# Value rows of a two-layer graph network set 400 words apart instead of 386

## What was changed

Each row of vhi, vlo, linhi and linlo gets 400 words (1600 bytes) instead of 386 (1544 bytes). The matmuls name the 386 words they want, since a row is now longer than that. The tiles grow, and those allocated behind them move; the copies, the flat views and the memsets are written as before.

```diff
     DX = D + 2
+
+    DROW = -(-DX // 16) * 16
...
-        vhi = sb("vhi", [P, 2 * NT, DX], F32R)
-        vlo = sb("vlo", [P, 2 * NT, DX], F32R)
+        vhi = sb("vhi", [P, 2 * NT, DROW], F32R)
+        vlo = sb("vlo", [P, 2 * NT, DROW], F32R)
...
-        linhi = sb("linhi", [P, NT, DX], F32R)
-        linlo = sb("linlo", [P, NT, DX], F32R)
+        linhi = sb("linhi", [P, NT, DROW], F32R)
+        linlo = sb("linlo", [P, NT, DROW], F32R)
...
-                        split_product(dst[:, 0:DX], [(athi[:, a, cols], atlo[:, a, cols], vhi[:, v, :], vlo[:, v, :])
+                        split_product(dst[:, 0:DX], [(athi[:, a, cols], atlo[:, a, cols], vhi[:, v, 0:DX], vlo[:, v, 0:DX])
...
-                        split_product(dst[:, 0:DX], [(athi[:, j, cols], atlo[:, j, cols], linhi[:, j, :], linlo[:, j, :])
+                        split_product(dst[:, 0:DX], [(athi[:, j, cols], atlo[:, j, cols], linhi[:, j, 0:DX], linlo[:, j, 0:DX])
```

## The computation

```python
# softmax layers (two)
u = einsum('bid,bjd->bij', h, h) / sqrt(384)
delta = softmax(u) * adj
attn = delta / (delta.sum(-1, keepdims=True) + 1e-10)
hl, hs, hr = h @ wl.T + b_l, h @ ws.T + b_s, h @ wr.T + b_r
ctx = (attn * upper) @ hl + diag(attn) * hs + (attn * lower) @ hr
h = relu(layernorm(ctx) * g + beta)
# exponential layers (two)
u = where_upper_or_diag(h @ (h @ W_left.T).T) + where_lower(h @ (h @ W_right.T).T)   # over sqrt(384)
e = exp(u) * adj
ctx = (e / (e.sum(-1) + 1e-10)) @ (h @ W_lin.T + b_lin)
h = relu(layernorm(ctx) * a + b)
```

## Where the time went without the edit

| | |
|---|---|
| median of 3 runs | 2550.09 us (2550.07 to 2550.48) |
| the profiled execution: its own time, its span | 2550.22 us, 2548.5 us |
| TensorE matmul busy, share of the span | 2498.9 us, 98% |
| VectorE, ScalarE, GpSimd busy | 1754.0, 1096.0, 1048.3 us |
| granted TensorE clock, mean | 0.995 |
| chain of waits: TensorE, VectorE | 74%, 15% |

### Its profile

How to read it: one execution, slowest core, us unless ns; L and a number is a source line. 1 busy time by engine, 2 the same in 40 slices (tenths; PEclk the granted TensorE clock), 3 DMA queues, 4 the chain that set the end, 5 groups by cost and what they waited for, 6 DMA issues and landing times.

```text
span 2548.5 us, 39534 instructions
## 1 busy us (share of the span) xinstructions
PE 2498.9 (98%) x14496; PEld 2381.1 (93%) x14496; DVE 1754.0 (69%) x4620; ACT 1096.0 (43%) x2093; POOL 1048.3 (41%) x1174
## 2 busy tenths in 40 slices
PE   7999999999999999999999999999999999999997
PEld 6998999999999999999999999999999999999897
DVE  4786577865768567785577856778567785677756
ACT  4443444444444434434443344434444443444443
POOL 3245541354314543245431555225452253523444
PEclk9999999999999999999999999999999999999999
DMA  6202141111311212121221212212123021331110
GB/s 218 94 13 106 71 151 66 72 57 51 134 66 72 75 65 101 66 90 60 83 89 57 91 60 102 90 37 90 60 102 107 20 91 59 111 108 37 39 59 26
DMA packets 80912, 200.48 MB, mean 79 GB/s; under 512 B 6480, under 2 KB 39760, under 8 KB 80720
## 3 DMA queue, kind: packets, MB, share of 16 engines
q1 hardware_dynamic: 80720, 197.95, 22.6%
HBM read 171.19 MB, written 26.74 MB: 78 GB/s over the span
## 4 chain that ended last, share of the span: by engine, by line
PE 74%; DVE 15%; ACT 4%; POOL 4%; issue 2%; DVEq 0%; ACTq 0%; POOLq 0%
PE bank L518 70%; PE bank L562 3%; DVE n L1017 2%; DVE n L1014 2%; DVE stats L1028 2%; DVE n L1010 1%; ACT n L684 1%; DVE xstats L812 1%; DVE e L913 1%; ACT n L690 1%; DVE x L863 1%; DVE vlo L798 1%; ACT e L695 1%; POOL hs L1102 1%; PE bank L619 1%
## 5 line engine op out<-in xcount | busy, mean ns | idle before, releaser
L518 PE MATMUL bank<-whi,hThi 128*128 128x384 f32 x1536 | 520.9, 339 | 5.1 <-ACT e L695 2.9
L518 PE MATMUL bank<-wlo,hThi 128*128 128x384 f32 x1536 | 517.6, 337 | 0.0
L518 PE MATMUL bank<-whi,hTlo 128*128 128x384 f32 x1536 | 517.5, 337 | 0.0
L1119 POOL TENSOR_TENSOR hTlo<-hTf,hThi 128x512 fp32r<-128x512 f32 x192 | 249.5, 1307 | 318.4 <-ACT hTf L733 311.7
L518 PEld LDWEIGHTS bank<-whi,hThi 128*128 128x128 f32 x1536 | 289.7, 189 | 7.4 <-issue 3.6
L518 PEld LDWEIGHTS bank<-wlo,hThi 128*128 128x128 f32 x1536 | 289.9, 189 | 1.4
L518 PEld LDWEIGHTS bank<-whi,hTlo 128*128 128x128 f32 x1536 | 289.6, 189 | 0.0
L737 ACT ACTIVATE vhi<-bank 128x512 fp32r<-128x512 f32 x192 | 113.1, 595 | 385.6 <-PE bank L518 385.6
L518 PE MATMUL bank<-vhi,hThi 128*128 128x256 f32 (+1 forms) x768 | 240.3, 313 | 5.5 <-issue 5.5
L518 PE MATMUL bank<-vhi,hTlo 128*128 128x256 f32 (+1 forms) x768 | 237.2, 309 | 0.0
L518 PE MATMUL bank<-vlo,hThi 128*128 128x256 f32 (+1 forms) x768 | 237.0, 309 | 0.0
(11 more groups left out here) (133 smaller groups left out, 6081.0 us busy)
## 6 DMA issues: line engine op xcount, KB each, us to landing
whi<-w_kept SPq DMA_DIRECT2D x84, 576.0 KB, 3.9
wlo<-w_kept SPq DMA_DIRECT2D x84, 576.0 KB, 4.9
adjT<-in_adj_t_dram SPq DMA_DIRECT2D x16, 1024.0 KB, 7.4
adj<-in_adj_dram SPq DMA_DIRECT2D x16, 1024.0 KB, 9.5
xin<-in_x_dram SPq DMA_DIRECT2D x32, 384.0 KB, 3.2
out_dram<-x SPq DMA_DIRECT2D x32, 384.0 KB, 2.9
w_kept<-whi SPq DMA_DIRECT2D x12, 576.0 KB, 5.6
w_kept<-wlo SPq DMA_DIRECT2D x12, 576.0 KB, 6.3
```

The source lines that it names most:

```text
L518: ins = pe.matmul(dst, a, c, start=(k == 0), stop=(k == total - 1))
L1119: pool.tensor_tensor(htlo[b][:, c, :], htf[:, relu_done.index[(b, l, c)] % HRING, :], hthi[b][:, c, :].bitcast(F32), ALU.subtract).then_in ...
```

## Measured

About level: a run takes 0.27% more time than it did.

The changed kernel takes 2556.42 us (median of 11 runs, 2555.77 to 2557.28) against 2550.07 us before (11 runs, 2548.69 to 2550.49): a ratio of 1.0027, 95% interval 1.0019 to 1.0035. It is slower by 6.35 us. The two profiled spans, 2548.5 and 2554.8 us, differ by 6.3 us, so the profile holds the loss.

A forecast was written before the change was run, and what follows sets the result against it. The prediction took TensorE, busy for 98% of the span, to bound the kernel. Its sum was 2550.1 - 1.1 = 2549.0 us, the gain from aligned value and linear rows, with a range of 2544.5 to 2551.5 us.

The forecast's parts named there:

- That TensorE sets the end: Whole kernel: TensorE bounds it, busy for 98% of the span, hardly waiting for the writers of the value rows.
- faster or slower copies into the value tiles would not show: Copies into vhi, vlo, linhi, linlo: no effect on time; the only listed wait is 0.2 us behind the vlo subtraction.
- What moves is the address at which a row begins, and only matmuls that stream these rows can turn that into time: Instructions, counts and sizes stay; only 3456 matmuls over vhi, vlo, linhi and linlo, 386 columns each, could change the time.
- The sum: Forecast total for the kernel: 2550.1 - 1.1 = 2549.0 us, no change by the bound of 0.2%.
- The estimate for the value rows themselves: Matmuls over value and linear rows: alignment gives back at most 5.9 us, 0.23% of the time; about 1 us counted.
- a fifth of at most 5.9 us: Share of the unexplained rest over value and linear rows counted as gain from alignment: about 1 us.
- The 1.3 and 2.2 ns: Unexplained rest per matmul over value and linear tiles, against 175.0 ns for 386 columns; 5.9 us in all.
- rows at a tile's start are no quicker than the others: Value and linear rows: given as a reason that the unexplained rest, at most 5.9 us, need not be alignment.
- The way to slower that was named: New spacing and shifted later tiles bring read-write conflicts: 2 ns on each of 3456 matmuls, 6.9 us, 2557.0 us; slower 0.05.

## Afterwards

### Why the prediction was wrong

The measured time, 2556.42 us, is 6.35 us above the 2550.07 us before; no change was forecast, 2549.0 us with a range of 2544.5 to 2551.5 us. For the 1.4 us that the range left above the old time, the prediction gave no reason.

The main cause is outside the tensors that the change is about. The four value tiles grow, every tile behind them starts 1344 bytes later, and the weight tiles go from 96 to 160 bytes past a multiple of 256. The 4608 matmuls that stream weight rows then follow one another at 175.8 instead of 173.8 ns, and all their distances together are 7.6 us longer. Two runs show it from both sides: the kernel before, its value tiles untouched and its weight tiles moved to an offset of 160 by unused bytes, took 2556.50 us (the tiles behind moved by 128 bytes there, which cost nothing in a run with the weights at 192, 2550.00 us), and the changed kernel with its weight tiles put back to an offset of 96 took 2550.67 us.

Point by point:

- That TensorE sets the end was right: its waits came to 32.1 us in all against 32.8 us before, and its busy time grew by 6.7 us where the span grew by 6.3 us. That faster or slower copies into the value tiles would not show was not put to the test: the copies kept their durations (548 ns for the subtraction into vlo, before and after).
- "What moves is the address at which a row begins, and only matmuls that stream these rows can turn that into time" is the step that failed. Addresses of all later tiles move too, among them those of the weights, which TensorE streams more often than the value rows: 4608 matmuls against 3456. The sum had no term for them, and they cost 7.6 us.
- The estimate for the value rows themselves was a gain of about 1 us (1.1 in the sum), a fifth of at most 5.9 us. Their distances came out 0.6 us shorter in all, and 0.9 us in each of the other two kernels with 400 words (0.1 to 0.6 us longer in the four with 386 words and moved weights), so the size was about right; but the fifth was a guess, and that it came so near is luck. The gain does not reach the time: with the weights back at 96 the kernel with 400 words took 2550.67 us, no less than before. The 1.3 and 2.2 ns by which value rows followed one another more slowly than weight rows, scaled to 386 columns, were thus in the main not a cost that rows on multiples of 64 bytes take away.
- One reading behind that guess was wrong for the linear tiles: that rows at a tile's start are no quicker than the others. In the trace of before, matmuls over the first row of the linear tiles followed one another at 175.1 ns, those over the other three rows at 179.1, 178.0 and 177.1 ns (distances of 250 ns and more left out). With 400 words the four rows stand at 176.8, 177.8, 176.2 and 177.5 ns: the first has become slower, two others quicker. In this order of work the first row also opens each sum, so the trace does not tell its address from its place.
- The way to slower that was named, the spacing "which also shifts every tile placed behind" with 2 ns on each matmul and 2557.0 us, had the right size, by luck, and half of the right cause, the shift. It laid the 2 ns on the matmuls over value rows, and for the reason of conflicts between reads and writes. The loss is as large where VectorE, ScalarE and GpSimd are mostly idle (174.1 to 176.5 ns), and stretches of weight matmuls with a DMA share of 0.03 and of 0.39 took the same 17.40 us, so conflict with either is not what this trace shows. It was given a chance of 5%, too little: where the later tiles would come to lie was not worked out.
- The trace of before could have warned. In it, 512-column matmuls followed one another at 228.0 ns where the stationary piece came from hThi, 128 bytes past a multiple of 256, and at 233.2 ns where it came from the weights, 96 past: an effect of address was there before the change, in tiles that the diff does not name.

The Trainium skill, page "SBUF — State Buffer", section "Operand start alignment", says of its rule on start addresses that it is about legality and not speed, and that the runs behind it timed nothing. No run here bears on the legality. On speed, operands of type float32r in this kernel, at starts that differ in their remainder by 256, gave distances that differ by up to 3.2 ns where the weights stream and up to 7.5 ns where they are stationary.

What stays open is why. That the time goes with the offset within 256 bytes is shown at five offsets, three of them with either spacing. No run tells whether the address alone counts or its distance from the other operand: hThi and hTlo stood at an offset of 128 in every kernel. And at 160 the offset is not the whole of it: there most of the long stretches of weight matmuls are slow and those of 27 are not, as the last section shows.

### What to carry to other kernels

Enlarging a tile moves every tile allocated behind it, so a change of padding has to be judged by the new addresses of all tiles that the bounding engine reads, the most-read first; here that was the weights. To test a padding alone, put unused bytes behind it so that later tiles keep their old remainder by 256, or allocate the changed tiles last. When TensorE is busy for 98% of the span, compare distances between starts, not durations: 0.3 us more per hundred weight matmuls in the long stretches made the loss here, and the mean duration showed it only as 338 instead of 337 ns.

### What the runs showed of the hardware that was not expected

The pace of a run of matmuls comes in steps rather than as a smooth function of the address. Each kernel has 32 stretches of 99 matmuls over weight rows (means here leave out distances of 250 ns and more). In the kernel before all 32 ran at 173.3 to 173.9 ns; with the weights at an offset of 224 all 32 ran at 176.6 or 176.7 ns; in the changed kernel, at 160, 30 ran at 176.7, one at 176.2 and one at 173.3 ns; with the weights alone moved to 160, six ran at 173.3, one at 175.9 and 25 at 176.7 ns. At 160 both the quicker and the slower pace thus occur.

Single distances show what the steps are: repeating patterns. In the long stretch from 705.19 us of the kernel before, distances settle after a dozen matmuls to 173, 173, 174 ns over and over. In the stretch from 706.40 us of the changed kernel they repeat 178, 175, 180, 174 ns, with 177 or 175 now and then, from the second distance to the end, whatever the other engines do meanwhile. The 32 stretches of 27 matmuls, which stand in the exponential layers, alternate between 175 and 171 or 172 ns in the same kernel at the same offset, and ran at 173.4 or 173.5 ns, quicker than the 173.8 to 174.2 ns before. Here is one, first and last matmul; its 26 distances take 4.51 us:

```profile
2526.50 0.34 PE L520 MATMUL bank<-whi,hThi 128*128 128x384 f32 x1
...
2531.01 0.34 PE L520 MATMUL bank<-whi,hTlo 128*128 128x384 f32 x1
```

So at 160 more than one pattern is possible, and the stretches at 176.7 ns hold theirs from their start to their end; what chooses the pattern, no run shows. At 224 the stretches of 27 were slow too, 176.5 to 176.7 ns.

The address of the stationary operand counts too: the distance was 226.7 ns per 512-column matmul with the weights at 128 past a multiple of 256, 233.2 to 233.4 ns at 96, 160 and 192, and 234.2 ns at 224. From 96 to 128 that is worth 11 us over 1728 matmuls. The records of the weight loads themselves do not show it: they last 187 or 188 ns at 96, 128, 192 and 224.

At the best offsets, and a granted clock of 1.00 in the stretches measured, 384 columns took 173.4 ns from start to start, 13.4 ns over 384 / 2.4 GHz, and 512 columns 226.7 ns, 13.4 ns over 512 / 2.4 GHz; at the worst offset it was 3.2 and 7.5 ns more than that. The Trainium skill, page "TensorE: Matmul & The Clock Gate", section "Wait — 56ns, not 53.3ns?", gives for back-to-back matmuls at full clock the columns over 2.4 GHz plus about 2.5 ns. The distances here are longer than that, but every matmul here has a weight load of its own, and no run shows how much of the 13.4 ns is the load's.
